# A decoder block on one core: two attentions in one pipeline, two heads in separate halves of the array's rows

## What was changed

Both attentions become one pipeline of 32 units (16 batches of self, then 16 of cross attention). In step t the kernel makes the scores of unit t+3, the shifted products of unit t, and the weighted sums of unit t-1; a table says which other work (turning a group, projecting it, splitting, storing or loading a tile of parts, parts of the router and of the experts) stands at the end of which step, on every engine's queue in the same order.

The two heads of a pair no longer share a product's rows. Each has 48 rows of its own (50 with the maxima), one from partition 0 and one from partition 64, so the zeros are gone, and a product names its half of the array's rows by `tile_position`. The parts of a group are a tile of three layers; the stacking (each part repeated for its products) is done when the tile is loaded back from DRAM, by six transfers. The first two tiles are split by ScalarE and VectorE, the others by GpSimd; for the context and the cross queries ScalarE makes the first part and GpSimd the other two. The products of a stretch of four pairs go to two banks, and one exponential covers both.

The experts take two products of 512 columns for a batch, VectorE multiplies four experts' results by their gates in one instruction, ScalarE the other four, GpSimd adds the halves and VectorE sums over the four. The router works on two halves of the batches. Means and variances come from `bn_aggr`. The loops are unrolled.

```diff
-ROWS = TERMS * 2 * D
-DEPTH = ROWS + 4
+ROWS = TERMS * D
+DEPTH = ROWS + 2
+AHEAD = 3
+TILES = [(k, g) for g in range(NG) for k in ("self_k", "self_q")] + [(k, g) for g in range(NG) for k in ("context_kv", "cross_q")]
+FAST = 2
+BEFORE = (("self_x", 0), ("self_k", 0), ("self_q", 0), ("self_x", 1), ("self_k", 1), ("self_q", 1), ("self_x", 2))
+AFTER = {
+    -3: (("self_k", 2),),
+    -2: (("self_q", 2),),
+    -1: (("split_a", 4), ("self_x", 3)),
+    0: (("split_b", 4), ("store", 4)),
+    1: (("load", 4), ("split_a", 5), ("self_k", 3)),
+    2: (("split_b", 5), ("store", 5), ("self_q", 3)),
+    3: (("load", 5), ("split_a", 6), ("context_x", 0)),
...
+    12: (("split_b", 10), ("store", 10), ("cross_q", 1)),
+    13: (("load", 10), ("split_a", 11), ("context_x", 2)),
+    14: (("split_b", 11), ("store", 11), ("context_kv", 2), ("moments", CROSS, 2)),
+    15: (("load", 11), ("split_a", 12), ("xh", CROSS, 2), ("cross_x", 2)),
...
+    39: (("route_max", 1), ("total", 3), ("expert", 5), ("combine", 3)),
+    40: (("total", 4), ("expert", 6), ("combine", 4), ("route", 1)),
+} | {34 + b: (("total", b - 2), ("expert", b), ("combine", b - 2)) for b in range(7, B)} | {
+    34 + b: (("total", b - 2), ("combine", b - 2)) for b in range(B, B + 2)}
...
-            def load_q(ph, b):
-                tokens, ring, own = places(b)
-                sp.dma_start(qst[0:ROWS, ring, :, own],
-                             scratch[Q].rearrange("t (r p) n -> (t r) p n", p=HALF)[:, :, tokens]).then_inc(
-                    stack_in[ph, b % GB // 2], 16)
-            def load_k(ph, b):
-                tokens, ring, own = places(b)
-                src = scratch[K if ph == SELF else CONTEXT_K].rearrange("t (d a p) n -> a (t d) p n", a=2, p=HALF)
-                for a in range(2):
-                    sp.dma_start(kst[a:ROWS:2, ring, a, :, own], src[a, :, :, tokens]).then_inc(stack_in[ph, b % GB // 2], 16)
+        def store(eng, n):
+            split_done(eng, m_fast, m_slow, n)
+            split_done(eng, l_fast, l_slow, n)
+            eng.dma_start(scratch[n].rearrange("t c n -> c t n"), part[n % 2][:, :, :]).then_inc(parts_out[n], 16)
+        def load(eng, n):
+            kind, g = TILES[n]
+            use = g + (NG if kind in ("context_kv", "cross_q") else 0)
+            keys = kind in ("self_k", "context_kv")
+            into = (kst if keys else qst)[:, use % RING, :, :].rearrange("r p n -> r (p n)")
+            eng.wait_ge(parts_out[n], 16)
+            if use >= RING:
+                eng.wait_ge(pair_full, pair_at["shifted", GB * (use - RING) + GB - 1, 1] + 1)
+            for a in range(2):
+                rows = scratch[n].rearrange("t (d a p) n -> a t d (p n)", a=2, p=HALF)[a]
+                for k, (first, terms) in enumerate(((0, 3), (3, 2), (5, 1))):
+                    src = rows[k:k + 1].broadcast_to([terms, D, HALF * TW]) if keys else rows[0:terms]
+                    eng.dma_start(into[64 * a + D * first:64 * a + D * (first + terms), :], src).then_inc(stack_in[n], 16)
...
-                    for p in range(4 * u, 4 * u + 4):
-                        last = pe.matmul(ps01[:, a, N * (p % 4):N * (p % 4) + N], qst[0:ROWS, q, p, own], kst[0:ROWS, q, a, p, own],
-                                         start=True, stop=True)
-                    last.then_inc(S[ph, "s_ps"], 1)
+            def scores(u, half):
+                ring, cols = in_stack(u)
+                if half == 0 and u % GB == 0:
+                    pe.wait_ge(stack_in[k_tile(u)], 16 * 6)
+                    pe.wait_ge(stack_in[q_tile(u)], 16 * 6)
+                at = single_at["scores", u, half, 0]
+                need(pe, single_free, at)
+                for p in range(GB):
+                    for a in range(2):
+                        rows = slice(64 * a, 64 * a + ROWS)
+                        ins = pe.matmul(ps_single[(at + a) % 2][:, N * p:N * p + N], qst[rows, ring, GB * half + p, cols],
+                                        kst[rows, ring, GB * half + p, cols], start=True, stop=True, tile_position=(64 * a, 0))
+                        if p == GB - 1:
+                            ins.then_inc(single_full, 1)
+            def shifted(u, half):
+                ring, cols = in_stack(u)
+                if half == 0:
+                    pe.wait_ge(shift_in[u % 4], 32 * (u // 4 + 1))
+                    if u == 0:
+                        pe.wait_ge(fill_out, 32)
+                ps = pair("shifted", u, half)
+                for p in range(GB):
+                    for a in range(2):
+                        rows = slice(64 * a, 64 * a + DEPTH)
+                        last = pe.matmul(ps[:, a, N * p:N * p + N], kst[rows, ring, GB * half + p, cols],
+                                         qst[rows, ring, GB * half + p, cols], start=True, stop=True, tile_position=(64 * a, 0))
+                last.then_inc(pair_full, 1)
...
-                def exponentials(b, u):
-                    for a in range(2):
-                        act.wait_ge(S[ph, "r_ps"], b.count(4, 2 * u + a + 1))
-                        if u == 0:
-                            need(act, S[ph, "pv"], b.count(1, -1))
-                        nc.scalar.activation(probs[b.slot(2)][:, u, a, :, :].rearrange("m p n -> m (p n)"), ps23[:, a, :],
-                                             ACT.Exp, scale=D ** -0.5).then_inc(S[ph, "exp_done"], 1)
+            def exponentials(u, half):
+                ps = pair("shifted", u, half)
+                need(act, pv, u - 1)
+                nc.scalar.activation(probs[u % 2][:, half, :, :, :].rearrange("m a p n -> m (a p n)"),
+                                     ps[:, :, :].rearrange("m k n -> m (k n)"), ACT.Exp, scale=D ** -0.5).then_inc(pair_free, 1)
...
+            def split_first(n):
+                wait_full(pool, n)
+                if TILES[n][0] in ("self_k", "self_q"):
+                    pool.wait_ge(parts_out[n - 2], 16)
+                    nc.gpsimd.tensor_copy(part[n % 2][:, 0, :], full[n % 2][:, :]).then_inc(h_slow, 1)
+                    pool.wait_ge(h_slow, n + 1 - FAST)
+                split_done(pool, l_fast, l_slow, n - 2)
+                nc.gpsimd.tensor_tensor(rest[n % 2][:, :], full[n % 2][:, :], part[n % 2][:, 0, :], ALU.subtract).then_inc(r_slow, 1)
+            def split_second(n):
+                pool.wait_ge(r_slow, n + 1 - FAST)
+                nc.gpsimd.tensor_copy(part[n % 2][:, 1, :], rest[n % 2][:, :]).then_inc(m_slow, 1)
+                pool.wait_ge(m_slow, n + 1 - FAST)
+                nc.gpsimd.tensor_tensor(part[n % 2][:, 2, :], rest[n % 2][:, :], part[n % 2][:, 1, :], ALU.subtract).then_inc(l_slow, 1)
...
+            def step(t):
+                if live(t):
+                    ph, b = unit(t)
+                    if b % GB == 0:
+                        pool.wait_ge(pair_free, pair_at["self_q" if ph == SELF else "context_kv", b // GB] + 1)
+                    need(pool, pv, t - 1)
+                    values = (vself if ph == SELF else vcross)[:, b, :].rearrange("m (j s d) -> m j s d", s=2, d=D)
+                    nc.gpsimd.tensor_copy(vpad[t % 2][:, :, :].rearrange("m j (s e) -> m j s e", s=2)[:, :, :, 0:D],
+                                          values).then_inc(vpad_done, 1)
+                u = t - 2
+                if 0 <= u < B:
+                    pool.wait_ge(att_done, u + 1)
+                    nc.gpsimd.tensor_tensor(hid[:, u, :], att[u % 2][:, :, :].rearrange("n h d -> n (h d)"), hid[:, u, :],
+                                            ALU.add).then_inc(self_hid, 1)
+                if crossing(t):
+                    if t == B:
+                        pool.wait_ge(pair_free, pair_at["offset", 0] + 1)
+                    pool.wait_ge(self_hid, t - B + 1)
+                    nc.gpsimd.tensor_tensor(hid[:, t - B, :], offset[:, :], hid[:, t - B, :], ALU.add).then_inc(cross_offset, 1)
+                for work in AFTER.get(t, ()):
+                    extra(*work)
+                u = t + AHEAD
+                if live(u):
+                    pool.wait_ge(single_free, single_at["scores", u, 1, 1] + 1)
+                    need(pool, shift_ps, u - 1)
+                    nc.gpsimd.tensor_copy(shift[u % 2][:, :, 0, :], smax[u % 2][:, :, :]).then_inc(shift_hi, 1)
+                    pool.wait_ge(shift_hi, u + 1)
+                    nc.gpsimd.tensor_tensor(shift[u % 2][:, :, 1, :], smax[u % 2][:, :, :], shift[u % 2][:, :, 0, :],
+                                            ALU.subtract).then_inc(shift_done, 1)
...
+                    pe.matmul(single(kind, g, 0)[:, :], xt_all[:, g, :], experts_s[:, 0:4, :].rearrange("h e o -> h (e o)"),
+                              start=True, stop=True).then_inc(single_full, 1)
+                    pe.matmul(pair(kind, g)[:, 0], xt_all[:, g, :], experts_s[:, 4:8, :].rearrange("h e o -> h (e o)"),
+                              start=True, stop=True).then_inc(pair_full, 1)
```

(245 more changed lines are left out.)

1079 lines of the change are left out of this document (427 added, 652 removed).

## The program it belongs to

```python
x = x + self_attention(layernorm(x))              # softmax(rope(q) rope(k)^T / sqrt(8)) v, no output product
x = x + cross_attention(layernorm(x), ctx, ctx)   # q, k, v with biases; out @ Wo.T + bo
h = layernorm(x)
probs = softmax(h @ router_w.T)                   # 8 experts
top, idx = top_k(probs, 2)
w = top / (sum(top) + 1e-6)
x = x + sum over the two of (h @ expert[idx] + top) * w
```

## The kernel as it stood

| | us |
|---|---|
| median of three runs | 280.75 |
| the profiled execution, span | 279.2 |
| TensorE (PE) busy | 227.6 (82%) |
| VectorE (DVE) busy | 201.5 (72%) |
| ScalarE (ACT) busy | 133.4 (48%) |
| GpSimd (POOL) busy | 120.6 (43%) |
| mean granted TensorE clock | 0.894 |

### Its profile

The page is one execution under the profiler, slowest core; times in us unless marked ns, Lnnn a source line. Parts: engine busy times, 40 slices in busy tenths (PEclk is TensorE's granted clock), DMA queues, the critical chain, the costliest instruction groups (busy, mean ns, idle before and its releaser), DMA issues.

```text
span 279.2 us, 7450 instructions
## 1 busy us (share of the span) xinstructions
PE 227.6 (82%) x2520; PEld 159.0 (57%) x2520; DVE 201.5 (72%) x510; ACT 133.4 (48%) x316; POOL 120.6 (43%) x270
## 2 busy tenths in 40 slices
PE   0597697959999989996627899999999866778991
PEld 0444365637777766763304677787877556445550
DVE  7779746676588868847767548888886572897884
ACT  1114445623566656683350356767777631034340
POOL 5297555872243423435332224234324430066664
PEclk9999599975799999999955569999999995799999
DMA  7902499905756557104065855445400000001111
GB/s 202 273 14 93 143 294 276 336 0 117 185 146 183 152 130 187 61 5 116 0 189 150 210 135 155 106 92 116 117 6 5 2 1 0 0 0 39 41 38 38
DMA packets 47328, 30.39 MB, mean 109 GB/s; under 512 B 3246, under 2 KB 46776, under 8 KB 47288
## 3 DMA queue, kind: packets, MB, share of 16 engines
q1 hardware_dynamic: 45216, 28.92, 38.7%
q10 hardware_dynamic: 2080, 1.05, 1.4%
HBM read 16.00 MB, written 13.63 MB: 106 GB/s over the span
## 4 chain that ended last, share of the span: by engine, by line
PE 56%; DMA 13%; DVE 12%; issue 7%; ACT 5%; POOL 4%; SPq 1%; DVEq 1%; POOLq 0%; ACTq 0%
PE ps L420 11%; PE ps L433 11%; PE ps L409 10%; DMA qst<-shift_t 8%; PE ps L536 7%; PE ps L458 4%; PE ps L375 3%; DMA raw<-in_L_attn_Wv 2%; PE ps L450 2%; PE ps L376 2%; DVE acc L887 2%; POOL part L938 2%; PE ps L477 2%; DMA qst<-scratch 2%; DVE xh L707 1%
## 5 line engine op out<-in xcount | busy, mean ns | idle before, releaser
L751 DVE TENSOR_REDUCE smax<-ps 128x4 f32<-128x512 f32 x128 | 82.3, 686 | 27.3 <-PE ps L409 24.6
L602 ACT ACTIVATE probs<-ps 128x512 f32<-128x512 f32 x128 | 68.9, 588 | 13.9 <-PE ps L420 13.8
L409 PE MATMUL ps<-kst,qst 96*128 96x128 bf16 x512 | 46.8, 241 | 8.9 <-DMA qst<-scratch 5.4
L409 PEld LDWEIGHTS ps<-kst,qst 96*128 96x128 bf16 x512 | 33.4, 107 | 24.4 <-issue 19.0
L420 PE MATMUL ps<-qst,kst 100*128 100x128 bf16 x512 | 43.4, 231 | 4.0 <-DMA qst<-shift_t 3.8
L433 PE MATMUL ps<-probs,vpad 128*32 128x128 f32 x1024 | 42.9, 287 | 0.0
L420 PEld LDWEIGHTS ps<-qst,kst 100*128 100x128 bf16 x512 | 33.4, 103 | 8.2 <-DMA qst<-shift_t 5.8
L536 PE MATMUL ps<-experts_s,xe 128*128 128x384 f32 (+1 forms) x96 | 32.0, 482 | 5.8 <-DVE acc L887 4.0
L969 POOL TENSOR_TENSOR shift<-smax,zeros 128x16 bf16<-128x16 f32 x32 | 7.1, 221 | 65.8 <-DVE smax L751 65.8
L433 PEld LDWEIGHTS ps<-probs,vpad 128*32 128x32 f32 x1024 | 25.2, 112 | 8.7 <-issue 5.2
L536 PEld LDWEIGHTS ps<-experts_s,xe 128*128 128x128 f32 x96 | 18.1, 200 | 19.4 <-issue 7.5
(11 more groups left out here) (121 smaller groups left out, 351.4 us busy)
## 6 DMA issues: line engine op xcount, KB each, us to landing
scratch<-part SPq DMA_DIRECT2D x16, 384.0 KB, 3.2
qst<-scratch SPq DMA_DIRECT2D x16, 384.0 KB, 4.2
kst<-scratch SPq DMA_DIRECT2D x32, 192.0 KB, 4.3
scratch<-part SPq DMA_DIRECT2D x16, 256.0 KB, 3.3
scratch<-part SPq DMA_DIRECT2D x16, 128.0 KB, 3.0
out<-hid SPq DMA_DIRECT2D x4, 256.0 KB, 2.3
hid<-in_x ACTq DMA_DIRECT2D x1, 768.0 KB, 7.1
experts_s<-in_L_ffn_expert_weights SPq DMA_DIRECT2D x1, 512.0 KB, 7.4
```

The costliest lines, as they stand in the source:

```text
L409: last = pe.matmul(ps01[:, a, N * (p % 4):N * (p % 4) + N], qst[0:ROWS, q, p, own], kst[0:ROWS, q, a, p, own], start=True, stop=True)
L602: nc.scalar.activation(probs[b.slot(2)][:, u, a, :, :].rearrange("m p n -> m (p n)"), ps23[:, a, :], ACT.Exp, scale=D ** -0.5).then_inc(S[ ...
L751: nc.vector.tensor_reduce(smax[b.slot(2)][:, a, 4 * u:4 * u + 4], ps01[:, a, :].rearrange("n (p m) -> n p m", p=4), AX.X, ALU.max).then_in ...
```

## A guess before measuring

The prediction took VectorE to limit each step, with GpSimd as full, and summed 37 us start, 154 us for 35 steps and 48 us tail to 239 us, stated as 241 us, 8 times in 10 between 223 and 264.

## Timing with the edit

The kernel now needs 20.5% more time.

The kernel takes 337.88 us (median of four runs, 336.17 to 339.67) against 280.52 us before: ratio 1.2053, 95% interval 1.197 to 1.2135. It is 57 us slower; the prediction was 241 us.

The account below looks back on a forecast made before the run.

Parts of the forecast that it names:

- I put that start at 37 us: Before the first scores: only two tiles must be split, stored and loaded, so they start at 37 us instead of 62.
- About 4.4 us: Each step of the joined attentions: no faster than before, about 4.4 us with cross projections folded in.
- 35 steps without a break: 154 us: Both attentions as one pipeline: 35 steps of about 4.4 us without a break, 154 us.
- Dropping the gap between them: Between self and cross attention: the change removes the wait of 25 us.
- Two heads in separate row halves should run beside each other: Score products on TensorE: the overlap takes up to 1.2 us of TensorE's time from a batch.
- VectorE then limits: Inside a step: VectorE's four maxima, 2.74 us, with sums, reciprocals and normalisations come to about 4 us; GpSimd as full.
- The slower side: Rival in the attentions: TensorE waits for GpSimd's shifts, steps of 5.7 us, 285 us; slower by over 1% had 0.06.
- each pass of a split: GpSimd's splits of later tiles: three or four passes of about 1.2 us each, 3.6 to 4.8 us in two steps.
- The tail: After the attentions: last router half, sixteen experts at about 2 us and the output, 48 us; old kernel's end 52 us.

## Review

### Why the prediction was wrong

The kernel got slower mainly because of how its score stacks (the rows of queries and keys that a group of four batches needs) are loaded from DRAM. The old kernel repeated the parts when it stored them and loaded a stack of 96 rows at a time. The new one repeats them on loading, in six transfers that write only 24, 16 or 8 rows each. With the repetition put back into the store, and a load made of two transfers of 48 rows, and nothing else changed, the kernel took 300.08 us instead of 337.88: 38 of the 57 us lost. With the later stores and loads left out altogether it took 299.95 us; that the two are equal is chance, since the first has a start 8.5 us shorter and attentions 7.6 us longer.

- **The way it costs.** In the kernel as changed, 0.13 to 0.20 of the sixteen DMA engines are busy, at 45 to 78 GB/s, in stretches of a key load; over the 16 us around it the mean is 0.22, with a store in it. The rows of the maxima (4 KB) that are issued behind it land 9.5 us later, the next tile's store lands late too (6.0 us in the median, 2.7 with 48-row loads), and the query load can be issued only then. With 48-row transfers the share is 1.00 at 213 GB/s, and each lands in about 6 us. TensorE stood idle 34.6 us in all in front of the first products of groups, which wait for their stack, and 10.7 us for the rows of the maxima; with 48-row loads 9.4 us and nothing. After such a wait it also runs at a granted clock of 0.50: its busy time for eight units (a unit is one batch of one attention) was 39.17 us at a mean clock of 0.82, and 32.21 us at 0.96 with 48-row loads.
- **What it is not.** Moving the small rows to ScalarE's queue changed nothing (341.08 us, waits of 8.7 to 11.1 us): the queue is not what they wait for. Runs of 1 KB instead of 8 KB, with key transfers of 8 rows, gave 5 us (333.11 us): the share of busy engines rose to 0.57 and the rate stayed at 70 GB/s. Loads of 48 rows were quick with runs of 8 KB and, in the old kernel, of 512 bytes (192 KB in 4.3 us). So it is the few rows to a transfer, not the length of a row's run; the number of transfers, which changed along with the rows, was not varied alone.
- **How many engines carry a load.** The Trainium skill, "DMA: Bandwidth & Descriptors", under "Why a DMA increments its semaphore by 16 and not by 1", has a transfer use the largest number of engines up to 16 that divides the slowest dimension of both its sides. By that rule, as an estimate, a key load's transfers, whose slowest dimension is the repetition (3, 2) or 8 rows, use 3, 2 and 8 engines, and 48 rows use 16; the trace agrees, with shares of 0.13 to 0.20 (two to three engines) and 1.00. The Trainium skill, "SBUF — State Buffer", under "Door 1: The DMA port swizzle", makes the bandwidth depend on how many of SBUF's ports the written partitions reach; the run with 8 rows to a transfer, with busier engines and no more bytes, fits that, but no run here tells ports and engines apart beyond that.
- **"I put that start at 37 us": wrong, the loads were not sized.** I counted the split of two tiles and took the store and the load as small. The first maximum came at 48.1 us, behind a first key load of 18.4 us, with TensorE idle 14.5 us for the stack. With 48-row loads that load took 6.6 us and the first maximum came at 40.0 us. I had also taken 62.28 us for the old kernel's first maximum; that is one on the chain, and the first is at 57.3 us. So the start won 9 us, not 25.
- **"About 4.4 us", "35 steps without a break: 154 us": wrong, this is the step that failed.** The step was a sum of the engines' busy times and had no term for the stack arriving. A unit took 6.7 us in the middle, and the attentions 224 us instead of 154. Dropping the gap between them was right, but every group of four now waits for its own store and load, where the old kernel paid a wait for parts once between the attentions.
- **"Two heads in separate row halves should run beside each other": right.** At a granted clock of 1.00 eight products took 0.40 us instead of 0.62, 0.9 us less for a batch. Where one half's four products stood before the other's, eight took 0.41 us and four of one half alone 0.39, so the halves do overlap.
- **"VectorE then limits": not shown, and too simple.** With 48-row loads, TensorE is busy 32.2 and VectorE 30.4 of 41.3 us for eight units, 4.0 and 3.8 us for a unit of 5.2. VectorE's own sum was sized well, but neither engine is full. In that run's chain a maximum waits for scores, the scores wait behind a projection or a weighted sum in TensorE's order, and these wait for a maximum or a normalisation; VectorE sits idle 37.6 us in front of its maxima over the whole run. Projections that the old kernel made in stages of their own now stand inside the steps.
- **The slower side, "GpSimd makes the shifts after the splits, in order, so TensorE waits for it in each step": not the cause.** TensorE waited 11.3 us in all for shifts, and 12.5 us in the run with 48-row loads that was 38 us faster. Without the later loads, leaving out the splits too brought 299.95 to 295.75 us. GpSimd was not as full as VectorE either: 22.6 us busy for eight units against 30.8. I had put each pass of a split at 1.2 us; the subtractions took 1.15, but the conversions 0.6.
- **The tail** was put at 48 us and took 63.2, against 56.5 in the old kernel (not 52: the row at 226.88 us, taken for the end of its cross attention, stands behind the last weighted sum at 222.7). The trace shows VectorE busy 46.8 us there where it was 40.7, and TensorE waiting 5.7 us while VectorE works through the first router half, which stands in its queue ahead of the last units' sums; no run isolated it.

What stays open: with 48-row loads the kernel is still 8% slower than the old one. In its trace the start is 17 us shorter, the attentions 31 us longer (196.0 against 165.4) and the tail 5 us longer. Letting the two banks be handed over one by one, and taking the later splits off GpSimd, gave 3 and 4 us in single runs without the later loads, no more than executions of one kernel differ by. The rest, the way the engines wait for each other in one order of steps, is read from the trace and was not isolated.

### What to carry to other kernels

When a change moves work from a store to a load, count the rows that each transfer writes and not only its bytes: loads in transfers of 8 to 24 rows, repeated on the way, left most of the DMA engines idle here, and the small transfers behind them paid. Before trusting a pipeline that replaces stages, give each step a term for its data arriving, store and load in series, beside the busy time of its engines; a wait that lets the granted clock fall is paid a second time in the products behind it. And two engines that are each 75% busy in a fixed order of steps may already be at their pace, so a sum over the busier one is a lower bound.

### What was not expected of the hardware

Small transfers issued from another engine's queue waited just as long behind the loads (8.7 to 11.1 us), so a second issuing queue gave no way past them here.

VectorE's normalisation of a tile (float32, scale and shift by a column) took longer while GpSimd was at work. Four of them in the kernel after, while GpSimd splits without a pause, and later with GpSimd idle:

```profile
29.67 3.65 DVE L300 TENSOR_SCALAR xh<-hid,moments,rstd 128x128 f32<-128x128 f32 x4
...
272.80 1.11 DVE L300 TENSOR_SCALAR xh<-hid,moments,rstd 128x128 f32<-128x128 f32 x4 [1.01 <-POOL rstd L913]
```

The same work takes 3.65 us or 1.11 us; all 48 take 23.6 us in the kernel after. The Trainium skill, "SBUF — State Buffer", under "Terms", has VectorE and GpSimd share a pair of ports that one instruction holds to its end, and the two rows agree with it, though they do not show the port itself. Putting the splits on GpSimd therefore seems not to be free for VectorE, though here it was a small part.
